# Pre-norm attention and a mixture of experts on one core: batch three's and four's routing and sends rearranged, the last 15 blocks' results copied and sent singly, the finish in halves

## The chip, the cores and the metric

The kernel runs on one core of one Trainium2 chip. The metric is the time of one execution on the device in microseconds (us), lower is better. Five engines work side by side, each through its own instructions in order: TensorE (PE in the rows; PEld is its weight loads), VectorE (DVE), ScalarE (ACT), GpSimd (POOL) and SyncE (SP), which here only issues DMAs. They wait for each other by semaphores.

## The reference, cut to what matters

```python
x = x + attn(layernorm(x))                  # x: 4 batches of 512 tokens, 128 channels; 16 heads of 8; v = k
flat = layernorm(x)                         # 2048 tokens
gate = softmax(flat @ w_gate.T)             # 8 experts
scores, idx = top_k(gate, 2)
cw = (one_hot(idx, 8) * scores[..., None]).sum(1)
h = gelu(einsum('td,edh->teh', flat, W1) + b1)   # hidden size 512
y = einsum('teh,ehd->ted', h, W2) + b2
x = x + einsum('ted,te->td', y, cw)
```

## The kernel before

Batches are numbered 0 to 3 in the code; the text calls them one to four. Attention runs batch by batch. Each batch has 16 slots (the last 17); in a slot TensorE computes score maxima (tile SM), scores of two pairs (ST) and the weighted values (AV), VectorE takes the row maxima, ScalarE the exponentials. The order of all engines is written out by hand: `misc_of_slot` and `misc_of_step` say which small job goes through the one PSUM bank MISC in which slot or step, and a job may fill MISC only when the one before it has been copied out (`misc_free`). Such jobs are transposes of q, k and x, the attention output (`out`), and for the experts `x2` (the normalized batch, turned), `lg` (logits), `rk` (ranks of the tokens within their experts) and `xg` (gathered token rows of a group, turned).

The expert part only multiplies tokens with the two experts that they chose. Batches one and two form half f=0, three and four half f=1. Each half has NB = 23 blocks of 128 rows, a block belonging to one expert, in groups of four (the sixth has three): 12 groups, 46 blocks. Routing of a batch is a chain: GpSimd adds the attention output to x (`add_out`), VectorE takes layernorm statistics (`second_stats`), GpSimd the inverse root (`inv_sqrt`) and the normalized rows (`ln_apply`), TensorE turns them (`x2`) and computes logits (`lg`), VectorE takes the two largest (`top_values`, `top_experts`, `name_top`, `choose`), TensorE ranks (`rk`), VectorE counts, opens blocks and computes each token's row (`count_new`, `add_up`, `open_blocks`, `place_experts`, `place`). Then GpSimd sends the rows to DRAM (`scatter`, eight indirect DMAs a batch, buffer `xs`), after splitting them in two halves of 16 bits (`rest_x2`, buffer `x2s`, which holds one batch).

After attention come 48 steps. Step i runs up(i) on TensorE (12 matmuls into UP), the MISC jobs of the step, and down(i-2) (into Y, a bank for a group of four blocks); VectorE adds b1, ScalarE takes the gelu. SP fetches each block's weights six blocks ahead (`fetch_weights`) and each group's rows two groups ahead (`load_slots`); the first load of a half waits until all 16 scatters of the half have landed (`scat`), and SP's later DMAs are queued behind that wait. Routing of batch four happens in steps 0 to 9, since the blocks of f=0 don't need it.

ScalarE copies a group's results from Y to `ysb`, a ring of three (`take_y`), when the group's last block is done, and GpSimd sends them block by block to `yt` in DRAM (`send_results`, 46 indirect DMAs). When all of a half's sends have landed, SP loads each batch's two results a token (`load_results`), VectorE multiplies them with the gate weights and adds them to x1 (`finish`, eight instructions a batch), and SP stores the batch (`store_out`). GpSimd's queue stands as follows before the change:

```python
                for g in range(2):
                    add_out(b, g)
                scatter_all(b - 1)
                add_out(b, 2)
            add_out(3, 3)
            inv_sqrt(3, 1)
            ln_apply(3, 1)
            rest_x2(3)
            scatter_all(3)
            for gq in range(NF * NQ):
                send_results(gq)
```

## Time and profile before

| | us |
|---|---|
| median of 3 runs | 365.57 |
| lowest, highest | 365.27, 366.27 |
| the profiled execution | 367.61 |
| its span, first to last instruction | 365.6 |
| TensorE busy in it | 308.3 (84%) |
| VectorE busy | 258.1 (71%) |
| ScalarE busy | 223.7 (61%) |
| GpSimd busy | 165.7 (45%) |

The rows are from the one profiled execution, on a time axis that starts at its first instruction. Its own time is 2.04 us above the median, so a duration of the rows is set against 367.61, and a difference is taken from the median. Attention takes the axis up to some 246 us, the experts up to some 345, the rest is the finish. Busy shares are means over these three stages.

### The profile page before, as it was taken

The numbers are of one execution on the slowest core, as the hardware profiler recorded it, in microseconds if no ns is written. First come the engines' busy times: TensorE is split into PE (matmuls) and PEld (weight loads), VectorE is DVE, ScalarE is ACT, GpSimd is POOL, SyncE is SP. The second block draws the span as 40 slices with busy tenths as digits, with TensorE's granted clock in tenths as the row PEclk, the third lists the DMA queues.
The fourth block names the chain that finished last, engine by engine and source line by source line (L and its number), as shares of the span: only waits on it lengthen the run. The fifth ranks groups of instructions, "written<-read, shape, count | busy, mean of one in ns | idle before, by whom it ended". The sixth has DMA issues, their size and how long they took to land.

```text
span 365.6 us, 7484 instructions
## 1 busy us (share of the span) xinstructions
PE 308.3 (84%) x2513; PEld 158.6 (43%) x2513; DVE 258.1 (71%) x650; ACT 223.7 (61%) x293; POOL 165.7 (45%) x218
## 2 busy tenths in 40 slices
PE   7987888998999899999897888885699999999700
PEld 3421222232333233233221222224599999999600
DVE  5687798878897998998999987732349444448204
ACT  1416767999876887677786676793246555555300
POOL 4997228311089002782003650027504777764640
PEclk9996999999999999999999999999579999999955
DMA  4979700110100110100110160004135777797114
GB/s 123 340 201 190 117 2 2 31 29 0 30 2 2 29 31 11 50 1 2 29 31 15 46 204 30 2 7 141 58 97 160 249 233 255 234 306 255 45 52 156
DMA packets 32840, 34.68 MB, mean 95 GB/s; under 512 B 3098, under 2 KB 23618, under 8 KB 32804
## 3 DMA queue, kind: packets, MB, share of 16 engines
q1 hardware_dynamic: 30308, 29.06, 28.2%
q0 software_dynamic: 2496, 5.15, 4.3%
q8 instruction: 21, 0.34, 0.4%
q14 instruction: 15, 0.12, 0.1%
HBM read 10.69 MB, written 9.25 MB: 55 GB/s over the span
## 4 chain that ended last, share of the span: by engine, by line
PE 45%; DVE 31%; issue 8%; ACT 7%; DMA 3%; POOL 3%; POOLq 1%; SPq 0%; DVEq 0%; ACTq 0%
DVE q_aug L867 20%; PE ST L1339 11%; PE AV L1267 8%; PE SM L1217 8%; ACT probs L774 4%; PE ST L1321 3%; PE ST L1323 3%; PE ST L1322 2%; DVE q_aug L874 2%; PE ST L1253 2%; DMA bqk<-L_attn_bk 2%; DVE stats L821 2%; PE MISC L1239 1%; POOL xs L562 1%; PE MISC L1298 1%
## 5 line engine op out<-in xcount | busy, mean ns | idle before, releaser
L867 DVE TENSOR_REDUCE q_aug<-SM 128x1 f16<-128x512 f32 x240 | 152.9, 686 | 24.4 <-PE SM L1217 22.8
L774 ACT ACTIVATE probs<-ST 128x1024 f32<-128x1024 f32 x128 | 124.7, 1025 | 42.7 <-PE ST L1253 42.6
L1217 PE MATMUL SM<-kTm,qT 128*128 128x512 f16 x240 | 81.6, 390 | 13.4 <-DVE q_aug L867 12.1
L1267 PE MATMUL AV<-probs,v_aug 128*32 128x512 f32 x512 | 69.1, 612 | 0.9 <-ACT probs L774 0.5
L562 POOL DMA_INDIRECT xs<-x2s,pos x32 | 31.8, 994 | 71.6 <-DVE pos L980 63.1
L1019 DVE TENSOR_TENSOR w<-ST,wblk 128x512 f32<-128x512 f32 x46 | 31.7, 690 | 40.1 <-PE ST L1323 37.5
L1217 PEld LDWEIGHTS SM<-kTm,qT 128*128 128x128 f16 x240 | 20.7, 98 | 83.7 <-DVE q_aug L867 79.0
L690 ACT ACTIVATE w<-w 128x512 f32<-128x512 f32 x46 | 29.0, 630 | 44.9 <-DVE w L1019 42.7
L572 POOL DMA_INDIRECT yt<-w,dest x46 | 44.7, 973 | 19.9 <-issue 13.4
L1339 PE MATMUL ST<-w 128*128 x368 | 52.7, 288 | 0.0
L1339 PEld LDWEIGHTS ST<-w 128*128 128x128 f32 x368 | 46.4, 198 | 0.1
L1321 PE MATMUL ST<-xgT,wblk 128*128 128x128 f16 x184 | 34.2, 223 | 0.5 <-issue 0.2
L1323 PE MATMUL ST<-xgT,wblk 128*128 128x128 f16 x184 | 34.2, 223 | 0.0
L1322 PE MATMUL ST<-xgT,wblk 128*128 128x128 f16 x184 | 34.2, 223 | 0.0
L1253 PE MATMUL ST<-qT,kTm 32*128 32x512 f16 x256 | 28.6, 389 | 2.1 <-ACT qT L666 1.2
L466 POOL TENSOR_TENSOR x<-xt,att 128x128 f32<-128x128 f32 x16 | 7.1, 457 | 48.1 <-DVE att L888 48.0
L1029 DVE SCALAR_TENSOR_TENSOR x<-probs,wgt,x 128x128 f32<-128x128 f32 x32 | 9.0, 346 | 16.0 <-DMA probs<-yt 15.9
L1253 PEld LDWEIGHTS ST<-qT,kTm 32*128 32x128 f16 x256 | 7.6, 91 | 28.2 <-issue 20.7
L1321 PEld LDWEIGHTS ST<-xgT,wblk 128*128 128x128 f16 x184 | 18.5, 100 | 2.6 <-issue 2.2
L1322 PEld LDWEIGHTS ST<-xgT,wblk 128*128 128x128 f16 x184 | 18.4, 100 | 0.5
L1323 PEld LDWEIGHTS ST<-xgT,wblk 128*128 128x128 f16 x184 | 18.4, 100 | 0.0
L1267 PEld LDWEIGHTS AV<-probs,v_aug 128*32 128x32 f32 x512 | 10.1, 108 | 17.7 <-issue 9.3
(176 smaller groups left out, 376.5 us busy)
## 6 DMA issues: line engine op xcount, KB each, us to landing
wblk<-wpk SPq DMA_DIRECT2D x46, 258.0 KB, 2.6
xg<-xs SPq DMA_DIRECT2D x10, 260.0 KB
xs<-xg SPq DMA_DIRECT2D x4, 520.0 KB, 9.8
w<-L_ffn_W SPq DMA_DIRECT2D x1, 2048.0 KB, 11.2
kTm<-kT SPq DMA_DIRECT2D x32, 64.0 KB, 2.0
probs<-yt SPq DMA_DIRECT2D x4, 512.0 KB, 4.5
xt<-L_attn_x SPq DMA_DIRECT2D x4, 256.0 KB, 6.7
out<-x SPq DMA_DIRECT2D x4, 256.0 KB, 3.1
```

The costliest lines, as they stand in the source:

```text
L562: pool.indirect_dma_start(out=xs[b // 2], out_offset=bass.IndirectOffsetOnAxis(ap=pos[:, b, r, t:t + 1], axis=0), in_=x2s[:, t, :], in_off ...
L572: pool.indirect_dma_start(out=yt[f], out_offset=bass.IndirectOffsetOnAxis(ap=dest[:, f, 4 * q + j:4 * q + j + 1], axis=0), in_=ysb[:, gq % ...
L774: act.activation(probs[:, n % 4, :, :], ST[:, n % 2, :, :], ACT.Exp, scale=SCALE).then_inc(exp_done, 1)
L867: dve.tensor_reduce(q_aug[:, b % 2, m % 4, m // 4, 24:25], SM[m % 2][:, :], AX.X, ALU.max, negate=True).then_inc(sm_max, 1)
L1019: dve.tensor_tensor(hb[:, v % 2, :].rearrange("p (c n) -> p c n", c=HC), UP[v % 2].rearrange("p (c n) -> p c n", c=HC), wblk[:, v % RW, 2 ...
L1217: pe.matmul(SM[m % 2][:, :], qT0[:, b % 2, h // 4, P * (m % 4):P * (m % 4) + P], kTm[:, b % 2, h // 4, h % 4, :], start=True, stop=True).t ...
L1253: mm = pe.matmul(ST[:, n % 2, k % 2, :], kTm[rows_h, b % 2, g, k, P * c:P * c + P], qT1[rows_h, g % 2, :], start=True, stop=True)
L1267: last = pe.matmul(AV[32 * j:32 * j + 32, :], v_aug[:, b % 2, c, 4 * g + j, :], probs[:, (2 * u + j // 2) % 4, j % 2, :], start=(c == 0), ...
L1321: pe.matmul(col, wb[:, P * c:P * c + P], xgT[:, gq % 2, j, 0, :], start=True, stop=False)
L1322: pe.matmul(col, wb[:, P * c:P * c + P], xgT[:, gq % 2, j, 1, :], start=False, stop=False)
L1323: last = pe.matmul(col, wb[:, F + P * c:F + P * c + P], xgT[:, gq % 2, j, 0, :], start=False, stop=True)
L1339: last = pe.matmul(dst, hf[:, v % HR, P * c:P * c + P], w2[:, bass.ds(expert[v], 1), P * c:P * c + P].rearrange("p a n -> p (a n)"), start ...
```

## The change

- GpSimd: batch three's eight scatters are no longer one run ahead of `add_out(3, 2)`. Three, `add_out(3, 2)`, three, `add_out(3, 3)`, one, root and normalization of batch four, the eighth, `rest_x2(3)`; then the sends of group 0, and only then batch four's scatters and the other sends.
- VectorE: the placing of batch three's tokens moves from slots 14 and 15 of batch four to slot 12. Steps of batch four's routing move from 4 to 10 to 7 to 14 (`x2` from step 3 to 5, `lg` from 4 to 6, `rk` from 6 to 10). The expert's number and the address of each row are written in `place`, no longer in `name_top`.
- Results of blocks 31 to 45 (`by_block`) go to 128 columns of SM0, SM1 and AV in turn, are copied by ScalarE one by one (`take_last_y`) and sent as each is copied.
- The gate exponential and gate weights of batch four move behind all blocks.
- Results of a batch are loaded and stored in two halves. For batches three and four ScalarE scales the first result (`weigh_first`), VectorE multiplies and adds the second and then adds the first (`finish_half`).
- TensorE gets seven filler matmuls (`keep_busy`) in slot 0 of batch one.

```diff
+    GROUPED = NB + 8
...
+        def by_block(v):
+
+            return v >= GROUPED
+
+        def y_place(v):
+
+            if by_block(v):
+                return [SM[0], SM[1], AV][(v - GROUPED) % 3][:, 0:P]
+            return Y[group_of(v) % 2][:, P * (v % NB % 4):P * (v % NB % 4) + P]
...
-            jobs = {0: [("out", b, 3)], 3: [("x2", b)], 4: [("lg", b)], 6: [("rk", b)]}.get(i, [])
+            jobs = {0: [("out", b, 3)], 5: [("x2", b)], 6: [("lg", b)], 10: [("rk", b)]}.get(i, [])
...
-                sp.dma_start(yg[:, b, :, :, :], yt[f][rows_b, :].rearrange("(t p r) c -> p t r c", p=P, r=2)).then_inc(yg_in[b], 16)
+                for h in range(2):
+                    rows_h = slice(2 * N * (b % 2) + N * h, 2 * N * (b % 2) + N * h + N)
+                    sp.dma_start(yg[:, b, 2 * h:2 * h + 2, :, :],
+                                 yt[f][rows_h, :].rearrange("(t p r) c -> p t r c", p=P, r=2)).then_inc(yg_in[b][h], 16)
...
-                sp.wait_ge(res_done, b + 1)
-                sp.dma_start(out[b].rearrange("(t p) c -> p t c", p=P), x1[:, b, :, :]).then_inc(out_dma, 16)
+                for h in range(2):
+                    sp.wait_ge(res_done, 2 * b + h + 1)
+                    sp.dma_start(out[b].rearrange("(t p) c -> p t c", p=P)[:, 2 * h:2 * h + 2, :],
+                                 x1[:, b, 2 * h:2 * h + 2, :]).then_inc(out_dma, 16)
...
-                pool.wait_ge(yev_done, gq + 1)
+                if not by_block(group_first(gq)):
+                    pool.wait_ge(yev_done, gq + 1)
                 pool.wait_ge(dest_done, gq + 1)
                 for j in range(group_len(gq)):
+                    if by_block(group_first(gq) + j):
+                        pool.wait_ge(ylast_done, group_first(gq) + j - GROUPED + 1)
...
-                scatter_all(b - 1)
-                add_out(b, 2)
-
+                if b < B - 1:
+                    scatter_all(b - 1)
+                    add_out(b, 2)
+
+            for k in range(3):
+                scatter(2, k)
+            add_out(3, 2)
+            for k in range(3, 6):
+                scatter(2, k)
             add_out(3, 3)
+            scatter(2, 6)
             inv_sqrt(3, 1)
             ln_apply(3, 1)
+            scatter(2, 7)
             rest_x2(3)
+            send_results(0)
             scatter_all(3)
-            for gq in range(NF * NQ):
+            for gq in range(1, NF * NQ):
                 send_results(gq)
...
+            def take_last_y(v):
+
+                gq, j = group_of(v), v % NB % 4
+                act.wait_ge(down_done, v + 1)
+                if j == 0:
+                    act.wait_ge(y_sent[(gq - 3) // NQ][gq % 3], ring_sent(gq - 3))
+                act.activation(ysb[:, gq % 3, j, :], y_place(v), ACT.Copy).then_inc(ylast_done, 1)
+
+            def weigh_first(b, h):
+
+                act.wait_ge(yg_in[b][h], 16)
+                for t in (2 * h, 2 * h + 1):
+                    act.activation(yg[:, b, t, 0, :], yg[:, b, t, 0, :], ACT.Copy, scale=wgt[:, b, t, 0:1]).then_inc(z_done, 1)
...
-                    if i == 6:
-                        gate_exp(b)
                     for v in todo[i - LAG - 1:i - LAG] if i > LAG else []:
-                        if v + 1 == group_first(group_of(v)) + group_len(group_of(v)):
+                        if by_block(v):
+                            take_last_y(v)
+                        elif v + 1 == group_first(group_of(v)) + group_len(group_of(v)):
                             take_y(group_of(v))
...
+            gate_exp(B - 1)
+            act.wait_ge(wgt_done, B)
+            for b in (2, 3):
+                for h in range(2):
+                    weigh_first(b, h)
...
-                dve.wait_ge(x2hi_done, b + 1)
                 link(dve.tensor_copy(topf[:, :, :], topi[:, :, 0:2]))
-                address(b)
...
             def place(b):
 
+                dve.wait_ge(x2hi_done, b + 1)
+                address(b)
...
+            def finish_half(b, h):
+
+                dve.wait_ge(yg_in[b][h], 16)
+                ts = slice(2 * h, 2 * h + 2)
+                for t in (2 * h, 2 * h + 1):
+                    last = dve.scalar_tensor_tensor(out=x1[:, b, t, :], in0=yg[:, b, t, 1, :], scalar=wgt[:, b, t, 1:2],
+                                                    in1=x1[:, b, t, :], op0=ALU.mult, op1=ALU.add)
+                link(last)
+                dve.wait_ge(z_done, 4 * (b - 2) + 2 * h + 2)
+                dve.tensor_tensor(x1[:, b, ts, :], x1[:, b, ts, :], yg[:, b, ts, 0, :], ALU.add).then_inc(res_done, 1)
...
+                if (b, s) == (B - 1, 12):
+                    open_blocks(b - 1)
+                    place_experts(b - 1)
+                    place(b - 1)
...
-                    if i == 4:
+                    if i == 7:
                         top_values(b)
                         top_experts()
-                    if i == 5:
+                    if i == 8:
                         name_top(b)
                         choose(b)
-                    if i == 6:
+                    if i == 10:
                         count_new(b)
                         add_up()
-                    if i == 7:
                         open_blocks(b)
+                    if i == 11:
                         place_experts(b)
                         place(b)
-                    if i == 8:
+                    if i == 13:
                         compare_ends()
-                        gate_weights(b)
-                    if i == 9:
+                    if i == 14:
                         name_blocks(1)
...
+            gate_weights(B - 1)
             for b in (2, 3):
-                for r in range(2):
-                    finish(b, r)
+                for h in range(2):
+                    finish_half(b, h)
...
-                if j == 0 and gq >= 2:
+                if not by_block(v) and j == 0 and gq >= 2:
                     pe.wait_ge(yev_done, gq - 1)
-                dst = Y[gq % 2][:, P * j:P * j + P]
+                if v >= GROUPED + 3:
+                    pe.wait_ge(ylast_done, v - GROUPED - 2)
+                dst = y_place(v)
...
+                    if (b, s) == (0, 0):
+                        keep_busy(3)
                     if s < 4 * G:
                         score_pair(b, s, 0)
                         score_pair(b, s, 1)
...
+                    if (b, s) == (0, 0):
+                        keep_busy(4)
```

## Rows read from the trace of the kernel before

**Rows 1.** Windows of TensorE: us, busy (instructions), granted clock, DMA share, GB/s.
```profile
252.00:259.30 7.30, 0.02 (x1) 0.72 0.23 79
259.30:268.80 9.50, 9.46 (x54) 0.50 0.33 107
```

**Rows 2.** GpSimd's timeline: start, us, line, operation [idle before <-what ended it].
```profile
33.60 1.74 POOL L529 TENSOR_SCALAR xn<-xt,rstd,shift 128x128 f32<-128x128 f32 x4
...
206.65 0.97 POOL L562 DMA_INDIRECT xs<-x2s,pos  x1 [0.30 <-issue]
...
244.42 1.13 POOL L562 DMA_INDIRECT xs<-x2s,pos  x1 [10.72 <-DVE pos L980]
...
258.74 1.74 POOL L529 TENSOR_SCALAR xn<-x,rstd,shift 128x128 f32<-128x128 f32 x4
...
278.25 1.12 POOL L562 DMA_INDIRECT xs<-x2s,pos  x1 [15.85 <-DVE pos L980]
...
287.33 0.97 POOL L562 DMA_INDIRECT xs<-x2s,pos  x1 [0.31 <-issue]
...
333.03 1.05 POOL L572 DMA_INDIRECT yt<-w,dest  x1 [0.30 <-issue]
...
344.34 0.97 POOL L572 DMA_INDIRECT yt<-w,dest  x1 [1.76 <-ACT w L698]
...
351.98 0.97 POOL L572 DMA_INDIRECT yt<-w,dest  x1 [0.30 <-issue]
```

**Rows 3.** VectorE's timeline, the same columns.
```profile
237.88 0.17 DVE L953 TENSOR_TENSOR first<-ends,nblk 128x8 f32<-128x8 f32 x1
...
243.45 0.17 DVE L980 CAST pos<-pos_f 128x8 uint32<-128x8 f32 x1
...
248.09 0.29 DVE L888 TENSOR_TENSOR att<-MISC,rden 128x128 f32<-128x128 f32 x1
...
256.31 0.38 DVE L828 BATCH_NORM_AGGREGATE mv<-stats 128x2 f32<-128x6 f32 x4
...
272.70 0.17 DVE L936 TENSOR_TENSOR excess<-ranks,room 128x8 f32<-128x8 f32 x1 [0.81 <-ACT ranks L723]
...
277.28 0.17 DVE L980 CAST pos<-pos_f 128x8 uint32<-128x8 f32 x1
...
340.05 0.69 DVE L1019 TENSOR_TENSOR w<-ST,wblk 128x512 f32<-128x512 f32 x1 [0.98 <-PE ST L1323]
...
341.72 0.69 DVE L1019 TENSOR_TENSOR w<-ST,wblk 128x512 f32<-128x512 f32 x1 [0.98 <-PE ST L1323]
...
358.30 4.54 DVE L1029 SCALAR_TENSOR_TENSOR x<-probs,wgt,x 128x128 f32<-128x128 f32 x16 [15.89 <-DMA probs<-yt]
```

**Rows 4.** Windows of TensorE at the start.
```profile
26.00:30.00 4.00, 2.48 (x14) 1.00 0.93 218
30.00:37.00 7.00, 5.86 (x23) 0.51 1.26 172
```

**Rows 5.** The chain that ended last: start, us, engine, what, line.
```profile
297.21 0.95 PE ST L1339 x8
...
299.33 0.95 PE ST L1339 x8
...
354.30 3.98 DMA probs<-yt
```

**Rows 6.** ScalarE's timeline of the last copies.
```profile
342.99 0.58 ACT L698 ACTIVATE w<-ST 128x512 f32<-128x512 f32 x1
...
344.73 0.49 ACT L698 ACTIVATE w<-ST 128x384 f32<-128x384 f32 x1 [1.16 <-PE ST L1339]
```

**Rows 7.** TensorE's timeline in batch one's first slots.
```profile
28.63 0.39 PE L1217 MATMUL SM<-kTm,qT 128*128 128x512 f16 x1 [0.57 <-DVE q_aug L867]
...
36.97 0.66 PE L1178 MATMUL MISC<-ident,xn 128*128 128x128 f32 x4
```

**Rows 8.** SP's DMA issues, the first loads of slots.
```profile
209.41 1.08 SPq L371 DMA_DIRECT2D xg<-xs  x2
```

More of the change, by code:

```diff
@@ L229, in preln_attention_moe @@
         yev_done = sem("yev_done")
+        ylast_done = sem("ylast_done")
+        wgt_done = sem("wgt_done")
+        z_done = sem("z_done")
         y_sent = [[sem(f"y_sent{f}{r}") for r in range(3)] for f in range(NF)]
-        yg_in = [sem(f"yg_in{b}") for b in range(B)]
+        yg_in = [[sem(f"yg_in{b}{h}") for h in range(2)] for b in range(B)]
         res_done = sem("res_done")
@@ L393, in load_results @@
                     sp.wait_ge(y_sent[f][r], ring_sent(NQ * f + 3 + r))
-                rows_b = slice(2 * N * (b % 2), 2 * N * (b % 2) + 2 * N)
-                sp.dma_start(yg[:, b, :, :, :], yt[f][rows_b, :].rearrange("(t p r) c -> p t r c", p=P, r=2)).then_inc(yg_in[b], 16)
+                for h in range(2):
+                    rows_h = slice(2 * N * (b % 2) + N * h, 2 * N * (b % 2) + N * h + N)
+                    sp.dma_start(yg[:, b, 2 * h:2 * h + 2, :, :],
+                                 yt[f][rows_h, :].rearrange("(t p r) c -> p t r c", p=P, r=2)).then_inc(yg_in[b][h], 16)
             def store_out(b):
-                sp.wait_ge(res_done, b + 1)
-                sp.dma_start(out[b].rearrange("(t p) c -> p t c", p=P), x1[:, b, :, :]).then_inc(out_dma, 16)
+                for h in range(2):
+                    sp.wait_ge(res_done, 2 * b + h + 1)
+                    sp.dma_start(out[b].rearrange("(t p) c -> p t c", p=P)[:, 2 * h:2 * h + 2, :],
+                                 x1[:, b, 2 * h:2 * h + 2, :]).then_inc(out_dma, 16)
             for n in range(2):
@@ L437, in _ @@
                 store_out(b)
-            sp.wait_ge(out_dma, 16 * B)
+            sp.wait_ge(out_dma, 16 * 2 * B)
         @block.gpsimd
@@ L800, in _ @@
                         empty_misc(job)
-                    if i == 6:
-                        gate_exp(b)
                     for v in todo[i - LAG - 1:i - LAG] if i > LAG else []:
-                        if v + 1 == group_first(group_of(v)) + group_len(group_of(v)):
+                        if by_block(v):
+                            take_last_y(v)
+                        elif v + 1 == group_first(group_of(v)) + group_len(group_of(v)):
                             take_y(group_of(v))
                 for v in todo[steps(b) - LAG - 1:] if b else []:
-                    if v + 1 == group_first(group_of(v)) + group_len(group_of(v)):
-                        take_y(group_of(v))
+                    take_last_y(v)
+            gate_exp(B - 1)
[3 more added lines that the diff above has]
+                    weigh_first(b, h)
         @block.vector
@@ L1010, in gate_weights @@
                 link(dve.reciprocal(grec[:, :], gsum[:, :]))
-                link(dve.scalar_tensor_tensor(out=wgt[:, b, :, :], in0=gexp[:, :, 0:2], scalar=1.0,
-                                              in1=per_tile(grec[:, :], 2), op0=ALU.mult, op1=ALU.mult))
+                dve.scalar_tensor_tensor(out=wgt[:, b, :, :], in0=gexp[:, :, 0:2], scalar=1.0,
+                                         in1=per_tile(grec[:, :], 2), op0=ALU.mult, op1=ALU.mult).then_inc(wgt_done, 1)
+                dve.wait_ge(wgt_done, b + 1)
             def add_b1(v):
@@ L1026, in finish @@
                 if r == 0:
-                    dve.wait_ge(yg_in[b], 16)
+                    for h in range(2):
+                        dve.wait_ge(yg_in[b][h], 16)
                 for t in range(T):
@@ L1033, in finish @@
                 else:
-                    last.then_inc(res_done, 1)
+                    last.then_inc(res_done, 2)
+            def finish_half(b, h):
+                dve.wait_ge(yg_in[b][h], 16)
+                ts = slice(2 * h, 2 * h + 2)
[5 more added lines that the diff above has]
+                dve.tensor_tensor(x1[:, b, ts, :], x1[:, b, ts, :], yg[:, b, ts, 0, :], ALU.add).then_inc(res_done, 1)
             def empty_misc(job):
@@ L1071, in behind_maxima @@
                     add_up()
+                if (b, s) == (B - 1, 12):
+                    open_blocks(b - 1)
+                    place_experts(b - 1)
+                    place(b - 1)
                 if s == 13:
-                    open_blocks(b - 1)
+                    if b < B - 1:
+                        open_blocks(b - 1)
                     gate_weights(b - 1)
-                if s == 14:
+                if b < B - 1 and s == 14:
                     place_experts(b - 1)
-                if s == 15:
+                if b < B - 1 and s == 15:
                     place(b - 1)
@@ L1167, in _ @@
                         finish((i - NB - 14) // 2, (i - NB - 14) % 2)
+            gate_weights(B - 1)
             for b in (2, 3):
-                for r in range(2):
-                    finish(b, r)
+                for h in range(2):
+                    finish_half(b, h)
         @block.tensor
```

## The prediction, written before the change was run

> **What bounds the kernel now.** I read the trace by stages. Windows over the handover from attention to experts come first [rows 1]: TensorE does 0.02 us of work in the 7.30 us from 252.00, and its granted clock falls while it idles; the next 9.50 us run at the 1.2 GHz level, so about 4.75 of them are lost too. The reader should see one hole with two prices, 7.3 and 4.75 us.
>
> Next GpSimd's timeline says why [rows 2]. Its queue is in order. From 244.42 it sends batch three's eight scatters, which waited 10.72 us for VectorE's positions. Only behind them come batch four's last two residual additions, the layernorm root and, at 258.74, the normalization that TensorE's transposes (job x2 of step 3) wait for. VectorE, too, is stuck behind it: its statistics wait for the residual, and end at 256.31 + 0.38 = 256.69 [rows 3].
>
> The same timeline shows GpSimd as the second bound: batch four's scatters go out from 278.25 and the 46 sends behind them at one per 1.275 us, (351.98 - 344.34)/6 [rows 2]. Near the end it has caught up and waits for ScalarE: at 344.34 it starts on four blocks whose copy began at 342.99, with three more behind [rows 2, 6]; the last seven sends thus run after TensorE has nothing left. The chain of waits then ends in the load (354.30, 3.98 us), and VectorE's 16 finishing instructions (358.30, 4.54 us) [rows 3, 5].
>
> Last, windows at the start [rows 4]: after a stretch with gaps (2.48 us busy of 4) the clock stands at 1.2 GHz for nearly all of 30 to 37.
>
> **The sum's base.** The profiled execution took 367.61 us (span 365.60), the median of the runs shown is 365.57. I take the terms in the profile's time and subtract them from the median. About 0.3% (1.1 us) is what can be told from no change.
>
> **Part one: seven filler matmuls in slot 0 of batch one.** A score matmul of the same shape has 0.39 us at 28.63 [rows 7], less when they follow each other. Three fall into the wait before the first score pair, four into the 0.57 us wait ahead of 28.63; I let 0.2 us stick out (bounds 0 and 4 x 0.39 - 0.57 = 1.0). If they hold the clock, the 7 us at half rate shrink. They don't shrink by half, because batch two's transposes need GpSimd's normalization: it ends at 33.60 + 1.74 = 35.34 and is paced by VectorE, which the filler doesn't speed up. Those transposes start at 36.97 [rows 7] and would start near 35.2, so I take 1.7 us; bounds -1 (the clock falls anyway and the filler delays the slot) and 2.3.
>
> **Part two: the handover.** I give times on the old time axis, before taking off those 1.7 us.
> Batch three's block opening ends at 238.05 today, but placing stands two slots later and ends at 243.62 [rows 3]. Placed at once (place_experts and place together 1.1 us, the address pair about 0.3) the positions are out at 239.5. GpSimd starts 0.8 us later, as at 244.42 against 243.62: first scatter 240.3, three gone by 244.0, residual 2 of batch four, three more by 248.2. Residual 3 needs VectorE's output of step 0 (248.09 + 0.29 = 248.38, unmoved): done at 248.9. One more scatter covers the statistics (mv at 250.7); root and normalization take as long as before, from 256.69 to 260.48 or 3.8 us, so the normalized batch is there at 254.5 instead of 260.5.
> Full-rate steps are 1.67 us, as the additions at 340.05 and 341.72 repeat [rows 3], and 2.12 with an xg transposition (297.21 to 299.33) [rows 5]. The hole opens at 252.0 [rows 1] behind step 3's up-projection. With x2 moved to step 5, down(1) (0.95 [rows 5]), step 4 (1.67) and up(5) (about 0.7) come first: x2 is reached near 255.2, 0.7 us after its input. No hole, and I expect no fall of the clock.
> A new wait appears: step 5 also holds xg of group 2 in the same MISC bank, so TensorE waits until VectorE's add (0.69 [rows 3]), the gelu and the copy-out (each about 0.6, like the copy at 342.99 [rows 6]) are through: 1.6 us. Queued behind it are down(3) and all later steps. Then: logits in step 6 (about 0.9), top values in step 7, choice in step 8 (265.1), ranks in step 10 behind xg of group 3 (0.4 idle), counting from 269.25. Counting to positions took 277.45 - 272.70 = 4.75 us, with other work between [rows 3]; in the same manner batch four's positions come at 274.05 instead of 277.45.
>
> **Part three: GpSimd's order.** rest_x2(3) now waits for the eighth scatter to land. A scatter lands 2.76 us after its start (206.65, load released at 209.41 [rows 2, 8]): 254.6 + 2.76, done at 259.2, needed at 274; covered. send_results(0) goes ahead of batch four's scatters; group 0 is copied at 261.7, its four sends run 262.5 to 267.6. Behind it stand the scatters, which can't start before 274.85, so 7 us of cover.
> Scatters then start at 274.85, the eighth 9.08 us later [rows 2] at 283.93, and 42 sends follow it: last start 285.2 + 41 x 1.275 = 337.5, if never starved.
> TensorE's own bound: SP loads group 6 only once those scatters have landed, 283.93 + 2.76 = 286.7, plus about 3 for the load (the row at 354.30 took 3.98 for twice the bytes). TensorE reaches xg 6 at 287.7 and idles 2 us. SP's weight fetches from block 23 on queue behind that wait; TensorE needs the first at 293, when it has landed. So down(19) moves from 299.33 [rows 5] to 290.25, 9.1 us earlier. The last copy (344.73 [rows 6]) falls at 335.6, and its send 0.3 + 0.77 us later (343.57 to 344.34) at 336.7.
> So GpSimd sets the end, by 0.8 us: 351.98 - 337.5 = 14.5 us. Bounds: 11 (positions no earlier than before) to 16.
>
> **Part four: single copies.** Blocks 31 to 45 leave through SM0, SM1 and AV with a copy each. Fifteen copies of about 0.3 us (a quarter of the columns of the 0.58 copy at 342.99 [rows 6], not a quarter of its time) cost ScalarE about 0.6 us a group, in idle time. TensorE's new wait (down(v) for the copy of v-3) holds up every later step, but that copy is due two steps earlier. What single sending buys is in the sum above: only block 45 is left behind the last copy. The weights of batch four move to the end, behind ScalarE's last copy at 336, ahead of the first load at 343: covered by 6 us.
>
> **Part five: finish in halves.** Four loads of 256 KB replace two. The first lands at about 3.1 us after issue (between 3.98/2 and 3.98). A half costs VectorE two products (4.54/16 = 0.284 each) and an addition of 128x256: no row; between 0.29 (128x128, 248.09) and 0.69 (128x512) [rows 3], I take 0.42. With hand-overs 1.1, times four: 3.1 + 4.4 = 7.5 us after the load's issue, today 358.30 + 4.54 - 354.30 = 8.54. ScalarE's scaling runs beside it. The last store is half as long: of today's 2.76 us to the span's end I take off 0.5. Gain 1.5; bounds -1 (all halves at 3.98, the addition at 0.69) and 3.
>
> **Sum.** 1.7 + 14.5 + 1.5 = 17.7; 365.57 - 17.7 = 347.9, I say 348.
>
> **The rivals.**
> (a) The clock falls at 30 anyway: part one gives 0, 349.6. The filler closes gaps in one slot only; that speaks for it. 0.12.
> (b) The idle time at group 6 grows, or both new stalls bring the clock down once as the 7.3 us did [rows 1]: 4.75 more, 352.7. Against it: 1.6 and 2 us stand between dense work. 0.14.
> (c) The edit doesn't do what it says: x2 still comes at 260.48, say because the positions of batch three stay late. Then 5.3 us and the 4.75 of the clock stay: 358. 0.04.
> (d) VectorE's 16 finishing instructions of batches one and two hold up GpSimd's sends by their whole 4.54 us, now that GpSimd is the bound: 352.4. Against it: today they run beside sends too, and the slowest of these, at 333.03, took 1.05 instead of 0.97 [rows 2]. 0.04. The Trainium skill (SBUF — State Buffer, "Who interferes with whom") has a VectorE instruction with two SBUF inputs block a GpSimd instruction that reads SBUF for its full length; by that rule (d) holds, by the row 0.1 us is lost.
> (e) Halves land no sooner than whole loads, and part five is at its lower bound, -1: 350.4. Against it: SP issues them one behind the other in one queue, so the first half of the bytes should be there first. 0.05. The Trainium skill (SBUF — State Buffer, "The DMA setup-cost knee") advises the largest single transfer, since each pays about 2 us whatever its size; by that rule (e) holds if the fixed parts don't overlap, and no row here shows a half.
> (f) Slower: TensorE stays at 1.2 GHz after the first new stall. Each microsecond there loses half, so it takes 35.4 us at that level to eat 17.7. Before, dense work brought it back after 9.5 us [rows 1]. 0.02.
> The forecast has 0.59; its own range is 345.5 to 350.5.
>
> **How the numbers follow.** 343 takes in the upper bounds of parts one to five (2.3 + 16 + 3 = 21.3, 344.3) and some more for steps I timed too long; 355 takes in (a), (b), (d) and (e) and leaves out (c) and (f). Faster by over 0.3%: all but (f) and a little, 0.96; within 0.02; slower 0.02.
>
> **What would show it.** Granted clock at full level from 14 to 60 and from 246 to the last matmul. Batch three's first scatter some 6 us earlier than 244.42; x2's transposes without a wait; a TensorE gap of some 1.6 us at step 5 and of some 2 at group 6, the latter put down to the scatters. GpSimd sending without a gap from batch four's first scatter (near 273) to the last send (near 336). The first finishing instruction some 3 us after the load. Wrong would be: starved sends near the end (then TensorE or ScalarE's copies bind), or positions of batch four later than 274.

## The result, and the profile after

The changed kernel takes 353.83 us (median of 4 runs, 352.17 to 354.43), beside 365.42 us before (365.12 to 366.27): a ratio of 0.967 (95% interval 0.964 to 0.971). The forecast was 348.0 us with a range of 343 to 355. So the direction and the range held, and 5.8 us of the forecast 17.6 are missing. The profiled execution of the changed kernel took 353.57 us, its span 351.6.

Windows of TensorE in the changed kernel, the stretches of [rows 1] and [rows 4] and, third, the one with the waits for groups 6 and 7: us, busy (instructions), granted clock, DMA share, GB/s.

```profile
252.00:259.30 7.30, 5.81 (x76) 1.00 0.61 194
259.30:268.80 9.50, 9.20 (x121) 1.00 0.49 163
268.80:300.00 31.20, 27.73 (x353) 1.00 0.63 203
26.00:30.00 4.00, 3.39 (x21) 1.00 0.87 214
30.00:37.00 7.00, 5.00 (x23) 0.77 1.20 207
```

The hole of 7.3 us is filled and the clock stays at 2.4 GHz there and up to 300, as forecast. At the start the clock still falls in this execution, only later: 0.77 over 30 to 37 instead of 0.51.

TensorE's timeline, the batches' transposes and the waits of the steps: start, us, line, operation [idle before <-what ended it].

```profile
37.18 0.66 PE L1244 MATMUL MISC<-ident,xn 128*128 128x128 f32 x4
...
254.21 0.61 PE L1357 MATMUL MISC<-ident,xn 128*128 128x128 f32 x4
...
256.30 0.62 PE L1349 MATMUL MISC<-ident,xg 128*128 128x128 f16 x8 [1.49 <-ACT att L753]
...
288.46 0.61 PE L1349 MATMUL MISC<-ident,xg 128*128 128x128 f16 x8 [1.83 <-DMA xg<-xs]
...
296.00 0.61 PE L1349 MATMUL MISC<-ident,xg 128*128 128x128 f16 x8 [1.48 <-DMA xg<-xs]
```

Batch two's transposes start at 37.18, no earlier than the 36.97 of [rows 7]. Batch four's x2 transposes have no wait. The two new stalls stand where they were forecast, with 1.49 us for 1.6 and 1.83 for 2. The third, 1.48 us at group 7, is not in the prediction. Down(19), the first expert step behind group 6's wait, in the changed kernel and before:

```profile
288.96 1.11 PE L1407 MATMUL ST<-w 128*128 x8
```

```profile
299.17 1.11 PE L1339 MATMUL ST<-w 128*128 x8
```

GpSimd's timeline, against [rows 2].

```profile
239.36 1.13 POOL L580 DMA_INDIRECT xs<-x2s,pos  x1 [6.05 <-DVE pos L1028]
...
252.08 1.74 POOL L547 TENSOR_SCALAR xn<-x,rstd,shift 128x128 f32<-128x128 f32 x4
...
273.60 0.97 POOL L580 DMA_INDIRECT xs<-x2s,pos  x1 [7.39 <-DVE pos L1028]
...
283.88 0.98 POOL L593 DMA_INDIRECT yt<-w,dest  x1 [0.31 <-issue]
...
315.31 0.98 POOL L593 DMA_INDIRECT yt<-w,dest  x1 [2.18 <-ACT w L728]
...
335.97 0.97 POOL L593 DMA_INDIRECT yt<-w,dest  x1 [0.69 <-ACT w L737]
...
339.82 0.98 POOL L593 DMA_INDIRECT yt<-w,dest  x1 [0.30 <-issue]
```

Batch three's scatters begin 5.06 us earlier than in [rows 2], the normalized batch stands at 252.08 + 1.74 = 253.82 instead of 260.48, batch four's scatters begin 4.65 us earlier. From there the sends follow each other at 1.285 us, until at 315.31 GpSimd waits for ScalarE. From 283.88 an unbroken row of 42 would have its last start at 283.88 + 41 x 1.285 = 336.57; it is at 339.82, the last of four that follow each other from 335.97. The 3.25 us between are waits for ScalarE's copies: 1.9 at 315.31 beyond the usual 0.30 between two sends, the rest from 328.56 on.

ScalarE's last copies, against [rows 6].

```profile
333.26 0.26 ACT L737 ACTIVATE w<-SM 128x128 f32<-128x128 f32 x1
334.40 0.63 ACT L720 ACTIVATE w<-w 128x512 f32<-128x512 f32 x1 [0.88 <-DVE w L1068]
334.93 0.26 ACT L737 ACTIVATE w<-AV 128x128 f32<-128x128 f32 x1
335.09 0.27 ACT L737 ACTIVATE w<-SM 128x128 f32<-128x128 f32 x1
335.68 0.28 ACT L737 ACTIVATE w<-SM 128x128 f32<-128x128 f32 x1 [0.32 <-PE SM L1407]
336.68 0.28 ACT L737 ACTIVATE w<-AV 128x128 f32<-128x128 f32 x1 [0.72 <-PE AV L1407]
```

These are the copies of blocks 41 to 45, with the last gelu between the first two. A send starts 0.77 us after its copy's end: block 42's copy, 334.93 + 0.26 + 0.77 = 335.96, is the one that GpSimd waits for at 335.97. Block 42's copy stands behind the gelu, and when it has come there are four sends to do, not one. Had only block 45 been left, its send would start at 336.68 + 0.28 + 0.77 = 337.73.

VectorE's last instructions, against 358.30 in [rows 3].

```profile
345.00 0.61 DVE L1091 SCALAR_TENSOR_TENSOR x<-probs,wgt,x 128x128 f32<-128x128 f32 x2 [5.87 <-DMA probs<-yt]
...
348.92 0.42 DVE L1095 TENSOR_TENSOR x<-x,probs 128x256 f32<-128x256 f32 x1
```

SP's DMA issues, against [rows 8].

```profile
285.38 0.37 SPq L385 DMA_DIRECT2D xg<-xs  x1
291.45 0.52 SPq L385 DMA_DIRECT2D xg<-xs  x1
...
342.16 1.90 SPq L410 DMA_DIRECT2D probs<-yt  x4
```

The first half of a batch is in use 2.84 us after its load is issued (342.16 to 345.00). From the start of the last send to the end of the span it takes 351.6 - 339.82 = 11.78 us, before 365.6 - 351.98 = 13.62.

The chain that ended last, its two loads behind attention, against [rows 5].

```profile
291.45 4.41 DMA xg<-xs
...
343.17 3.94 DMA probs<-yt
```

Group 7's load, issued at 291.45 behind group 6's and four weight fetches, took 4.41 us to land and is on the path that sets the end.

### The profile page after: what moved, and what is told of

It is laid out like the page before. It is cut to its first block, busy times and chain, and to the rows that moved or that the text cites. A ratio compares the mean times of both kernels' runs of the same rounds, so it can differ in the third digit from the quotient of the medians.

```text
span 351.6 us, 7531 instructions
## 1 busy us (share of the span) xinstructions
PE 303.9 (86%) x2520; PEld 155.0 (44%) x2520; DVE 256.8 (73%) x646; ACT 225.7 (64%) x311; POOL 166.3 (47%) x218
## 4 chain that ended last, share of the span: by engine, by line
PE 48%; DVE 30%; ACT 8%; issue 5%; DMA 5%; SPq 2%; POOLq 0%; POOL 0%; DVEq 0%; ACTq 0%
DVE q_aug L915 21%; PE AV L1333 9%; PE SM L1283 8%; PE ST L1407 7%; ACT probs L818 5%; PE ST L1387 3%; PE SM L1407 3%; PE ST L1389 3%; PE ST L1388 3%; DVE q_aug L922 2%; PE ST L1319 2%; DMA bqk<-L_attn_bk 2%; PE MISC L1305 1%; DVE stats L869 1%; PE AV L1407 1%
## 5 line engine op out<-in xcount | busy, mean ns | idle before, releaser
L1407 PE MATMUL ST<-w 128*128 x248 | 34.4, 282 | 0.0
L1387 PE MATMUL ST<-xgT,wblk 128*128 128x128 f16 x184 | 33.2, 219 | 0.6 <-issue 0.5
L1389 PE MATMUL ST<-xgT,wblk 128*128 128x128 f16 x184 | 33.2, 219 | 0.0
L1388 PE MATMUL ST<-xgT,wblk 128*128 128x128 f16 x184 | 33.2, 219 | 0.0
L1407 PEld LDWEIGHTS ST<-w 128*128 128x128 f32 x248 | 30.1, 192 | 0.0
L1387 PEld LDWEIGHTS ST<-xgT,wblk 128*128 128x128 f16 x184 | 18.0, 98 | 2.5 <-issue 2.0
L1388 PEld LDWEIGHTS ST<-xgT,wblk 128*128 128x128 f16 x184 | 18.0, 98 | 0.4
L1389 PEld LDWEIGHTS ST<-xgT,wblk 128*128 128x128 f16 x184 | 18.0, 98 | 0.0
L553 POOL TENSOR_TENSOR wpk<-w,wpk 128x512 f16<-128x512 f32 x8 | 9.2, 1156 | 18.1 <-ACT wpk L774 18.1
```

Of the source, the lines that this page charges most:

```text
L1387: pe.matmul(col, wb[:, P * c:P * c + P], xgT[:, gq % 2, j, 0, :], start=True, stop=False)
L1388: pe.matmul(col, wb[:, P * c:P * c + P], xgT[:, gq % 2, j, 1, :], start=False, stop=False)
L1389: last = pe.matmul(col, wb[:, F + P * c:F + P * c + P], xgT[:, gq % 2, j, 0, :], start=False, stop=True)
L1407: last = pe.matmul(dst, hf[:, v % HR, P * c:P * c + P], w2[:, bass.ds(expert[v], 1), P * c:P * c + P].rearrange("p a n -> p (a n)"), start ...
```

## The experiments

Each run has two theories. Theory A: the mechanism is the forecast one. Of the missing time, part was never there to gain in the median, since the profiled execution of before was slower than it; the rest is the late load of group 7 and the four sends behind block 42's copy, with GpSimd a close second bound. Theory B, the rival, differs from run to run and stands with each. Six runs a kernel (one of the kernel before), beside runs of the kernel before on the same chip: 365.5 us in the first comparison (the changed kernel again, no filler, more filler, group 7 earlier), 366.02 in the second (sends behind scatters, no single copies, whole finish, steps back) and 366.24 in the third (the rest). Across comparisons the ratios are what counts.

**The changed kernel again.**

> The changed kernel again, beside its variants on one chip. Both theories: within 0.5% of its first median of 353.8 us, a ratio to the kernel before between 0.964 and 0.971.

353.2 us (352.59 to 355.04), ratio 0.966 (0.963 to 0.970).

**No filler in slot 0 of batch one.**

```diff
-                    if (b, s) == (0, 0):
-                        keep_busy(3)
...
-                    if (b, s) == (0, 0):
-                        keep_busy(4)
```

> Without the seven filler matmuls. Theory A (the filler only puts the fall of TensorE's clock off from 30 to 34 us, and batch two's transposes come no more than 0.4 us sooner): within 0.8 us of the changed kernel on this chip. Theory B (the filler is worth the 1.7 us of the prediction, and the loss against the forecast lies elsewhere): 1.7 us slower than it.

353.24 us (352.46 to 357.39), ratio 0.967 (0.962 to 0.972): no difference that can be told. Two windows of TensorE at the start, first of the changed kernel's second profile, then of this one:

```profile
30.00:37.00 7.00, 4.79 (x29) 1.00 1.23 206
```

```profile
30.00:37.00 7.00, 4.11 (x22) 1.00 1.26 203
```

With the filler or without it, the clock stays at 2.4 GHz here, while it fell to 0.77 in the first profile of the same changed kernel. So this fall comes in some executions and not in others, and it is no fixed price of either kernel. Whether the transposes come sooner with the filler can't be read from these two profiles: the one without starts them at 37.56 and the other at 36.08, but it was 1.7 us late ahead of the filler's place already (19.76 for 18.08).

**Nine filler matmuls more, in slot 1.**

```diff
-                    if (b, s) == (0, 0):
+                    if b == 0 and s <= 1:
                         keep_busy(3)
...
-                    for bb, m in sm[1:3]:
+                    for bb, m in sm[1:2]:
                         score_max(bb, m)
+                    if (b, s) == (0, 1):
+                        keep_busy(6)
+                    for bb, m in sm[2:3]:
+                        score_max(bb, m)
```

> Nine more filler matmuls in slot 1 (three before its first score pair, six between its second and third maximum). Theory A: the granted clock then stays at its full level from 14 to 50 us, batch two's transposes start near 36.0 instead of 37.2 as soon as GpSimd's normalization is there, and the time falls by 1.0 to 1.5 us. Theory B: the clock is not what holds that slot; no change, or up to 1 us slower for the filler's own time.

352.06 us, ratio 0.962 (0.959 to 0.965). All six runs, 351.58 to 352.41, lie below the fastest of the changed kernel beside them, 352.59. More filler is worth 1.1 us and takes the spread from 2.5 to 0.8 us. The clock stands at 1.00 over 30 to 37 in all three profiles of kernels with this filler (this one and the two below that contain it), and in three of the eight with the seven matmuls alone, where the other five show 0.76 or 0.77. That fits theory A and is too few to show it. Theory A's way is not what the two profiles have: the transposes start at 36.01 here and at 36.08 in the changed kernel's second profile, and in them 0.8 us is a shorter wait for group 7, 1.62 for 2.39, which differs by as much between the changed kernel's own two profiles (1.48 and 2.39). Where the gain comes from stays open.

**Group 7's rows loaded right behind group 6's.**

```diff
-                if v == group_first(gq) and gq + 2 < NF * NQ:
+                if v == group_first(gq) and gq + 2 < NF * NQ and gq != 5:
                     load_slots(gq + 2)
+                if v == group_first(4):
+                    load_slots(7)
```

> SP loads group 7's rows right behind group 6's, ahead of four weight fetches. Theory A (TensorE sets the end, and its 1.48 us wait for group 7 comes from SP's queue, which caught up with fetches at 1.2 us each): that wait goes, the last send starts 1.5 us earlier, the time falls by 1.3 to 1.5 us. Theory B (GpSimd's 1.285 us per send sets the end, or the load lands late wherever it stands): under 0.4 us.

350.6 us (350.05 to 351.70), ratio 0.958 (0.955 to 0.962), 2.6 us less than the changed kernel beside it, whose profile has 2.39 us of wait at group 7, more than the 1.48 that the expectation went by. That wait, then TensorE's timeline of the kernel with the earlier load, groups 6 and 7:

```profile
295.11 0.61 PE L1349 MATMUL MISC<-ident,xg 128*128 128x128 f16 x8 [2.39 <-DMA xg<-xs]
```

```profile
287.31 0.61 PE L1351 MATMUL MISC<-ident,xg 128*128 128x128 f16 x8 [1.25 <-DMA xg<-xs]
...
292.81 0.61 PE L1351 MATMUL MISC<-ident,xg 128*128 128x128 f16 x8
```

The second wait is gone and the whole of it comes back at the end, as theory A has it. That settles this term.

**Group 0's sends behind batch four's scatters.** Its four sends stood ahead of them, in time that GpSimd had to wait anyway.

```diff
-            send_results(0)
             scatter_all(3)
-            for gq in range(1, NF * NQ):
+            for gq in range(NF * NQ):
                 send_results(gq)
```

> Group 0's four sends go back behind batch four's scatters. Theory A (GpSimd is a close second bound: it ran some 3 us ahead at the end): four sends of 1.285 us move behind the scatters, an unbroken row of sends from there would end near 341.5 on the axis of the changed kernel's profile instead of the measured 339.8, so 1.5 to 2 us slower than the changed kernel. Theory B (GpSimd has slack throughout): no change.

355.93 us (355.31 to 356.91), ratio 0.973 (0.968 to 0.977): some 2.3 us worse than 0.966. An unbroken row from the first send behind the scatters would have its last start at 283.38 + 45 x 1.285 = 341.2, near theory A's 341.5; it is at 342.51, the last of four behind a wait for block 42's copy. Waits in this kernel (us in total, times, longest), two windows of TensorE, and GpSimd's last wait:

```profile
ACT w L727 <- DMA yt<-w,dest: 7.3, 1, 7.3
PE ST L1406 <- ACT w L719: 2.9, 1, 2.9
```

```profile
288.00:292.00 4.00, 1.14 (x8) 0.61 0.71 250
292.00:296.00 4.00, 4.00 (x29) 0.53 0.60 182
```

```profile
338.65 0.98 POOL L593 DMA_INDIRECT yt<-w,dest  x1 [0.70 <-ACT w L736]
```

The loss comes by another way than theory A's. ScalarE's copy of group 3 waits for its place in `ysb` until group 0's sends, now later, have landed, the gelu stands behind that copy, and TensorE, which has just waited 1.4 us for group 6, idles 2.9 us for it. Its clock falls in these windows, and its last blocks are late. By how much GpSimd alone would be late can't be read from this run.

**No single copies.** Blocks 31 to 45 leave in groups again.

```diff
-    GROUPED = NB + 8
+    GROUPED = NF * NB
...
                 for v in todo[steps(b) - LAG - 1:] if b else []:
-                    take_last_y(v)
+                    if v + 1 == group_first(group_of(v)) + group_len(group_of(v)):
+                        take_y(group_of(v))
```

> Results of all blocks are copied by groups of four from two banks as before the change; the rest is the changed kernel. Theory A: the last two groups leave seven sends behind the last copies, where single copies leave four: the last send starts some 3.9 us later (three more sends of 1.285), so 3 to 4 us slower. Theory B (the end is set by GpSimd's row of sends, whatever the copies): under 1 us.

358.42 us (355.5 to 360.77), ratio 0.978 (0.973 to 0.983): 4.2 us worse. GpSimd's last seven sends in it, the first and the last:

```profile
339.32 0.97 POOL L593 DMA_INDIRECT yt<-w,dest  x1 [2.01 <-ACT w L728]
...
347.02 0.98 POOL L593 DMA_INDIRECT yt<-w,dest  x1 [0.30 <-issue]
```

Seven sends stand behind the last wait for a copy, as in [rows 2], where the changed kernel has four. Three sends more are 3.9 us, near the 4.2 of the ratios. The profile, though, is of the slowest of the six runs (360.77), with TensorE's clock at 0.57 over 296 to 300 behind a wait of 2.8 us for group 7, and its last send is 7.2 us later than the changed kernel's. The runs spread over 5.3 us, so the size is less sure than the direction.

**Whole loads, finish and stores at the end.** The four half loads become two, VectorE does all 16 products again, and two stores replace four.

```diff
-                for h in range(2):
-                    sp.dma_start(yg[:, b, 2 * h:2 * h + 2, :, :], ...
+                sp.dma_start(yg[:, b, :, :, :], ...
...
-                for h in range(2):
-                    finish_half(b, h)
+                for r in range(2):
+                    finish(b, r)
```

> Results are loaded, finished and stored a whole batch at a time, by VectorE alone, as before the change. Theory A: the stretch from the last send to the end goes back from 11.8 to 13.6 us, so 1.5 to 2 us slower. Theory B (halves win nothing, since each load and store has its own fixed part): within 0.5 us.

355.62 us (354.3 to 357.81), ratio 0.974 (0.969 to 0.979): 2.7 us worse by the ratios. In the profiles the way from the last send's start to the end of the span is 352.2 - 338.62 = 13.58 us, beside 11.78: 1.8 us, near the forecast 1.5. Loads, ScalarE's share and stores are undone together, so what each of them is worth is not shown.

**Routing steps of batch four back at 3, 4, 6 and 7.** GpSimd's new order, the single copies and the halves stay.

```diff
-5: [("x2", b)], 6: [("lg", b)], 10: [("rk", b)]
+3: [("x2", b)], 4: [("lg", b)], 6: [("rk", b)]
...
-                    if i == 7:
+                    if i == 4:
                         top_values(b)
                         top_experts()
...
-                    if i == 11:
+                    if i == 7:
                         place_experts(b)
                         place(b)
```

> Batch four's routing stands in its old steps (x2 in step 3, logits 4, ranks 6, places 7), with GpSimd's new order kept. Theory A (GpSimd's order closes the hole, and the later steps only delay batch four's scatters): TensorE waits some 2 us for the normalized batch at step 3 but not for MISC at step 5, batch four's first scatter starts at 266 to 268 instead of 273.6, neither group 6 nor group 7 is waited for, and the time falls by 2 to 4 us. Theory B (the later steps are needed): a hole of 3 us or more at step 3, the clock falls as before the change, 3 us or more slower.

354.05 us, ratio 0.967 (0.961 to 0.972), but the six runs are in two groups: 350.47 and 350.79, and 353.93 to 355.43. The profile is of the 350.79. TensorE's x2 and GpSimd's first scatter of batch four in it:

```profile
252.26 1.53 PE L1357 MATMUL MISC<-ident,xn 128*128 128x128 f32 x4 [1.54 <-POOL xn L547]
```

```profile
268.28 0.98 POOL L580 DMA_INDIRECT xs<-x2s,pos  x1 [0.31 <-issue]
```

A wait comes back at step 3, the scatters start 5.3 us earlier, and groups 6 and 7 have no wait. Why four runs are slower the profile can't say, but the granted clock over the whole execution is known for each run: 0.979 and 0.978 in the two shorter ones, 0.967 to 0.974 in the four longer ones. So TensorE ran longer at its low level in these four.

**The same with eight filler matmuls ahead of x2.** They stand in the stretch in which TensorE waits.

```diff
+                    if (b, i) == (B - 1, 3):
+                        keep_busy(8)
                     for job in misc_of_step(b, i):
                         fill_misc(job)
```

> The routing steps back at 3, 4, 6 and 7 as in the run before, with eight filler matmuls ahead of the x2 transposes in step 3, where TensorE waits some 2.3 us. Theory A (the slower runs of that kernel are those in which the clock falls behind this wait): the times lie in one group near 350.6, ratio near 0.959. Theory B (something else makes them slower): still two groups, 350.6 and 354 to 355, median near 354.

351.89 us (350.92 to 352.30), ratio 0.959 (0.954 to 0.964): one group, as theory A has it, with nothing changed but TensorE's idleness before x2. The granted clock of all six is 0.981 to 0.985. So the four runs of the kernel without this filler had the lower clock; that it fell behind this wait, and is all that slowed them, is argued from the filler's place and not shown, since none of the four has a profile. By the ratios this kernel is some 2.7 us faster than the changed one, with intervals that just touch: once TensorE had work in the stretch ahead of x2, the later routing steps were not needed.

**Group 7 earlier and more filler.**

> The changed kernel with group 7's rows loaded right behind group 6's and nine more filler matmuls in slot 1. Theory A (two independent terms on the same chain): the gains add up, -2.6 and -1.1 us, near 349.8, ratio 0.955. Theory B (the filler gave its microsecond only through the same late load, which then waits less): no better than the loads alone, 350.6 to 351, ratio 0.958.

350.9 us (350.38 to 351.53), ratio 0.957 (0.953 to 0.962). A's 349.8 us is below all six runs, and these lie as those with the earlier load alone (350.05 to 351.70), as theory B has it. But the kernel before is 0.7 us slower in this comparison, and the interval holds A's ratio of 0.955 as well as B's 0.958: the runs speak for B and do not settle it. GpSimd now sends without a longer gap from 282.93 until 329.72, and its last send starts at 336.91, where the load alone had 337.19. An unbroken row would have had it at 282.93 + 41 x 1.285 = 335.6. GpSimd's last wait in this kernel:

```profile
333.07 0.97 POOL L595 DMA_INDIRECT yt<-w,dest  x1 [0.70 <-ACT w L739]
```

So here too the end hangs on block 42's copy, and GpSimd's row would end 1.3 us sooner. That GpSimd keeps the gains from adding is thus not what the rows show.

**All of them: steps back with filler, filler in slot 1, group 7 earlier.**

> All three together: steps back with filler ahead of x2, filler in slot 1, group 7's rows loaded behind group 6's. Theory A: the steps' early positions already take the waits for groups 6 and 7 away, so the earlier load adds little; GpSimd is the bound from 268.3 on and sends without a gap, 349 to 349.5, ratio 0.955, about as the kernel with the loads and the filler alone. Theory B (the routing order is a term of its own): 347.5 or less, ratio under 0.951.

350.55 us (350.23 to 351.00), ratio 0.956 (0.951 to 0.961). Theory A's ratio of 0.955 lies within the interval, though its 349 to 349.5 us are below all six runs; theory B's, under 0.951, lies just outside. A's reason does not hold: GpSimd is not the bound, it waits 2.36 and 2.30 us for copies at 304.55 and 311.69. GpSimd's last wait and ScalarE's copy of block 42 in it:

```profile
333.20 0.98 POOL L595 DMA_INDIRECT yt<-w,dest  x1 [0.69 <-ACT w L739]
```

```profile
332.16 0.26 ACT L739 ACTIVATE w<-AV 128x128 f32<-128x128 f32 x1
```

TensorE waits for neither group here and GpSimd's scatters are 5.8 us earlier (267.81), yet the last send starts at 337.05. It hangs on block 42's copy: 332.16 + 0.26 + 0.77 = 333.19, and three sends more, 333.20 + 3 x 1.285 = 337.06. So the end, near 337 as in the kernel above, is set by TensorE's steps and that order of copies, and GpSimd's earlier scatters win nothing. Copying block 42 ahead of the last gelu was not tried.

**The kernel before, profiled once more.**

> The kernel before, profiled once more. Theory A (the sum was taken from a profiled execution slower than its own median, because the clock fell at 30 in it by chance): here the clock need not fall between 30 and 37, and where it does not the last send starts about 2 us earlier than 351.98, near 350, with a span near 363.5; the hole from 252 and the half clock behind it are as before. Theory B (the early fall belongs to the kernel before): the clock falls at 30 again, last send near 352, and the gap of 4 us between the forecast and the time lies elsewhere.

363.94 us, span 361.9, beside 367.61 and 365.6 in the profile that the prediction used. Its windows of TensorE:

```profile
30.00:37.00 7.00, 4.91 (x32) 1.00 1.22 194
252.00:259.30 7.30, 1.26 (x4) 0.76 0.23 84
259.30:268.80 9.50, 9.20 (x95) 0.82 0.32 104
```

and GpSimd's first scatter of batch four and its last send:

```profile
274.61 1.12 POOL L562 DMA_INDIRECT xs<-x2s,pos  x1 [13.51 <-DVE pos L980]
...
348.44 0.97 POOL L572 DMA_INDIRECT yt<-w,dest  x1 [0.30 <-issue]
```

The same kernel, without any fall of the clock at 30, and with a shorter one behind the hole: 0.82 over the 9.50 us that stood at 0.50 in [rows 1]. Its last send starts 3.54 us before the 351.98 of [rows 2]; 1.30 of that is there at batch three's first scatter (243.12 for 244.42), and 3.64 at batch four's. This is theory A, except that the half clock behind the hole is not as before but shorter, so that more than its 2 us are gone. The time, 363.94, is not a middle one either: it lies 1.5 to 2.3 us below the medians of the kernel before (365.42 to 366.24), as the first profile lies 1.4 to 2.2 above. The granted clock over the whole execution is 0.947 in the first and 0.967 in the second, and 0.946 to 0.966 in the 33 runs beside the experiments: the four at 0.947 or less took 367.87 to 368.72 us, the five at 0.963 or more 363.73 to 364.95.

## Why the prediction was right, and where its sizes were off

**What held.** The hole and its clock fall are gone because x2 is ready in time: 253.82 for the forecast 254.5 less 1.7, that is 252.8. The new MISC wait is 1.49 for 1.6, group 6's 1.83 for 2; batch four's scatters begin at 273.60 for 274.85 less the 1.7 of part one, that is 273.15. The addition of 128x256 is 0.42, as taken, and the finish gained 1.84 for 1.5. Down(19) is 10.2 us earlier than before (288.96 for 299.17), forecast 9.1 and 1.7. Up to here the working is right within about a microsecond, and at the end of this stretch within 0.6.

**What of this was luck.** Part one's 1.7 us did not come: batch two's transposes are 0.2 us later than before. Yet VectorE's output of step 0, which the prediction calls unmoved beyond these 1.7, is 0.79 us earlier (247.30 for 248.09 [rows 3]). So the rest of attention won 1.0 us that the prediction has nowhere, and the two second profiles have the same 1.0. VectorE's rows in batch one's routing, before and after:

```profile
124.62 0.16 DVE L912 CAST topf<-topi 128x8 f32<-128x8 uint32 x1
...
125.25 1.28 DVE L867 TENSOR_REDUCE q_aug<-SM 128x1 f16<-128x512 f32 x2
```

```profile
124.82 0.16 DVE L959 CAST topf<-topi 128x8 f32<-128x8 uint32 x1
...
125.01 1.29 DVE L915 TENSOR_REDUCE q_aug<-SM 128x1 f16<-128x512 f32 x2
```

Before, the expert's number and the address stood between the two, ahead of the maxima; in `place` they cost less. The next maxima come 0.44 us sooner here, and the same step of some 0.4 us stands in the two batches after it. The prediction put this move at nothing, and it hid more than half of part one's miss. No run takes it back alone.

The time also lies in the stated range, but not for the reasons for which its upper end was put at 355: of (a), (b), (d) and (e) only (a) came, in part. And no run takes back the earlier placing of batch three or the new place of its scatters alone, so which of the two closed the hole is not shown. With x2 back in step 3 TensorE waits 1.54 us for it instead of 7.32, so most of the hole is closed without the later step.

**What failed.**

1. *The sum's base.* The terms were read from an execution that was 2.0 us above the median, and taken from the median. Parts of the terms were likely that excess: the clock's fall at 30 and the full 9.5 us at 1.2 GHz, neither of which the second profile of before has. That one is as far below the median, so what a middle execution has of them is not shown. Between the two first profiles the gain is 367.61 - 353.57 = 14.0 us; between medians it is 11.6.
2. *The last sends* (parts two and four, "only block 45 is left behind the last copy"). The last send starts 2.1 us after block 45's copy would let it (339.82 against 337.73). Four sends stand behind block 42's copy, which the in-order queue of ScalarE puts behind the last gelu. The prediction looked at the last copy alone. It also had GpSimd's row set the end; instead GpSimd waited for copies at 315.31 and from 328.56 on, which the prediction itself names as a sign that it is wrong there.
3. *The second load* (part two). Group 7 was not looked at. SP issues its load only after group 6's and four weight fetches, it took 4.41 us to land where I had taken about 3 for group 6's, and TensorE lost 1.48 us and some 0.7 more, most of it in the steps around it: from down(19) to the last copy it took 336.68 - 288.96 = 47.72 us, before 344.73 - 299.17 = 45.56 [rows 6].
4. *Part one.* The filler is worth nothing that can be told by itself (no filler: the same time), and in the profiled execution the clock fell all the same; batch two's transposes came at 37.18 instead of near 35.2. With nine matmuls more it is worth 1.1 us, in a way that stays open.

At the start of the last send the forecast was 337.5 - 1.7 = 335.8 and the profile has 339.82, 4.0 late. The forecast took the later of two ends, GpSimd's at 335.8 and TensorE's, 0.8 earlier, at 335.0. By TensorE's the miss is 4.8: 0.6 at down(19), 2.2 from there to the last copy, 2.1 by the sends. Those 4.0, less 0.3 that the finish gained more, and the 2.0 of the base make 5.7 of the 5.8 us.

**The rivals.** (a) came in part: the clock fell, later, in that one execution, and over the profiles of kernels with this filler in five of eight. (b) did not: a further wait came, but the clock stayed at 2.4 GHz through all three. In two variants it did fall behind longer waits nearby: 0.61 and 0.53 around one of 2.9 us (group 0's sends later), 0.57 behind one of 2.8 us (no single copies). (c) did not. (d) did not: the slowest of the 46 sends took 1.01 us, the median 0.98. VectorE's 16 instructions ran beside them from 320.97 to 327.3, and the slowest send, at 326.88, lost 0.03 us. The Trainium skill (SBUF — State Buffer, "Who interferes with whom") has a VectorE instruction with two SBUF inputs contend with a GpSimd instruction that reads SBUF, which the prediction took; the same section also says that a DMA was not seen stalled by `tensor_tensor`, and these rows, of another VectorE instruction with two such inputs, come out the same way. (e) did not: the first half was there 2.84 us after its issue, and whole loads, finish and stores together cost 1.8 us more from last send to end. The Trainium skill (SBUF — State Buffer, "The DMA setup-cost knee") advises the largest single transfer for transfers that are bound by DMA; here the work behind the first half starts at 345.00, while a later one is under way until 343.17 + 3.94 = 347.11. (f) did not.

## What to carry to other kernels

Take the terms of a sum and its base from the same execution, and look whether the clock stood in it as in the others, before calling a stretch at 1.2 GHz a gain to be had. When a load is moved into a queue's tight place, follow the next load of that queue too, and when a last copy is timed, count what is still to be sent behind the last copy that was *waited for*. Gains that were measured one by one need not add, so measure them together, and before calling an engine the bound look whether it still waits at the end.

## What the runs showed of the hardware

The clock's fall is not a property of a kernel alone: of two profiles of the kernel before, one stood at 0.51 over 30 to 37 and the other at 1.00, and the stretch behind the same hole ran at 0.50 in one and 0.82 in the other. Two profiles of the changed kernel show 0.77 and 1.00 over 30 to 37. Over 33 runs of the kernel before, time goes with the granted clock of the whole execution: four runs at 0.947 or less took 367.87 us and more, five at 0.963 or more 364.95 and less.

A row of indirect sends goes at one per 1.275 us in the kernel before and 1.285 in the changed one, 0.98 of it busy and 0.30 between two, when nothing is waited for. The slowest of 46 took 1.05 us in the kernel before and 1.01 in the changed one.

A load of a group's rows (260 KB) landed in some 3 us after its issue behind the scatters (285.38, used at 288.46), and in 4.41 us, six microseconds later, beside weight fetches and sends.
